# Attention values as the stationary operand in 32-row column strips, with a transposed output

## The diff under test

The values become the stationary operand. Each head's 16 columns of values stand beside 16 columns of zeros, and two heads accumulate into one strip of 32 output rows: features in rows, queries in columns. The probabilities PT are the moving operand, 128 columns. A group of four heads fills two strips, and the order of its heads is 0, 2, 1, 3. The output is already transposed, so `o` and its transposes go; instead the inverse row sums, spread over 16 columns per head, are transposed (`t_rinv`) and VectorE multiplies the evicted strips by them. The row sums of groups 0 and 1 come from the accumulator of the exponentials on ScalarE, those of groups 2 and 3 from a reduction on VectorE. The eviction to `oT` leaves ScalarE. On TensorE the fourth score matmul of a batch stands directly behind the third.

```diff
-        vaug = [sb(f"vaug{i}", [S, NH, HD + 1]) for i in range(2)]
+        vpad = [sb(f"vpad{i}", [S, NH // 2, 3, HD]) for i in range(2)]
...
-            def t_o(b):
-                wait(pe, z["norm_done"], b * G + G)
-                wait(pe, z["lg_done"], b)
-                of = o[:].rearrange("q h d -> q (h d)")
-                for c in range(C):
-                    m = pe.transpose(M[0][:, c * S:(c + 1) * S], of[:, c * 128:(c + 1) * 128], ident[:])
-                m.then_inc(z["oT_ready"], 1)
...
-                for n in range(GH):
-                    m = pe.matmul(PB[g % 2][:, n * (HD + 1):(n + 1) * (HD + 1)], PT[g % 2][:, n, :],
-                                  vaug[par][:, g * GH + n, :], start=True, stop=True)
+                first = g * GH % CH
+                for n in (0, 2, 1, 3):
+                    at_row = (first + n) // 2 * 2 * HD
+                    v = vpad[par][:, (g * GH + n) // 2].rearrange("k t d -> k (t d)")[:, n % 2 * HD:(n % 2 + 2) * HD]
+                    m = pe.matmul(PB[g % 2][at_row:at_row + 2 * HD, 0:S], v, PT[g % 2][:, n, :],
+                                  start=(n % 2 == 0), stop=(n % 2 == 1))
                 m.then_inc(z["pv_ready"], 1)
+
+            def t_rinv(b):
+                wait(pe, z["rinv_done"], b + 1)
+                wait(pe, z["lg_done"], b)
+                for c in range(C):
+                    m = pe.transpose(M[0][:, c * S:(c + 1) * S],
+                                     rinv[:, c * 128:(c + 1) * 128], ident[:])
+                m.then_inc(z["rinvT_ready"], 1)
...
                 if tail:
-                    t_o(i - 1)
+                    t_rinv(i - 1)
                     linger(i, last=3)
                 if attn:
                     scores(i, 2)
+                    scores(i, 3)
...
                 if attn:
-                    scores(i, 3)
                     transp(i, 0)
...
                 if first == 0:
                     wait(act, z["max_done"], b * G + (g + 1))
+                    wait(act, z["rinv_done"], b)
                 for n in range(first, last):
-                    m = act.activation(P[:, g, n, :], P[:, g, n, :], ACT.Exp, bias=nmax[:, g, n:n + 1])
+                    summed = rsum[:, g * GH + n:g * GH + n + 1] if g < 2 else None
+                    m = act.activation(P[:, g, n, :], P[:, g, n, :], ACT.Exp, bias=nmax[:, g, n:n + 1], accum_out=summed)
...
-                if tail:
-                    evac(two(oT), M[0][:, 0:C * S], "oT_ready", "oT_done", i - 1, "x1_ready", i - 1)
...
-            def norm(b, g):
+            def sums(b, g):
+                wait(dve, z["exp_done"], b * G + (g + 1))
+                dve.tensor_reduce(out=rsum[:, g * GH:(g + 1) * GH], in_=P[:, g], axis=AX.X, op=ALU.add)\
+                    .then_inc(z["sum_done"], 1)
+
+            def inverse(b):
+                wait(dve, z["exp_done"], b * G + 2)
+                wait(dve, z["sum_done"], (b + 1) * 2)
+                wait(dve, z["rinvT_ready"], b)
+                wait(dve, z["lg_ready"], b)
+                dve.reciprocal(rinv.rearrange("q (h d) -> q h d", d=HD),
+                               rsum[:].unsqueeze(2).broadcast_to([S, NH, HD])).then_inc(z["rinv_done"], 1)
+
+            def evac(b, g):
                 wait(dve, z["pv_ready"], b * G + (g + 1))
-                pvo = PB[g % 2][:, 0:GH * (HD + 1)].rearrange("q (n d) -> q n d", d=HD + 1)
-                dve.reciprocal(rsum[:, g % 2, :], pvo[:, :, HD]).then_inc(z["rsum_done"], 1)
-                wait(dve, z["rsum_done"], b * G + (g + 1))
-                wait(dve, z["oT_ready"], b)
-                dve.tensor_tensor(out=o[:, g * GH:(g + 1) * GH, :], in0=pvo[:, :, 0:HD],
-                                  in1=rsum[:, g % 2, :].unsqueeze(2).broadcast_to([S, GH, HD]), op=ALU.mult)\
-                    .then_inc(z["norm_done"], 1)
+                if g == 0:
+                    wait(dve, z["x1_ready"], b)
+                rows = slice(g % 2 * 4 * HD, (g % 2 + 1) * 4 * HD)
+                dve.tensor_copy(oT[rows, g // 2, :], PB[g % 2][rows, 0:S]).then_inc(z["evac_done"], 1)
+
+            def norm(b):
+                wait(dve, z["evac_done"], (b + 1) * G)
+                wait(dve, z["rinvT_ready"], b + 1)
+                oTf = oT[:].rearrange("p c t -> p (c t)")
+                dve.tensor_tensor(out=oTf, in0=M[0][:, 0:C * S], in1=oTf, op=ALU.mult).then_inc(z["oT_done"], 1)
...
+                if tail:
+                    evac(i - 1, 3)
+                    norm(i - 1)
                 if within(i, -2):
                     ranked(i - 2)
...
-                    norm(i, 0)
+                    evac(i, 0)
...
-                    norm(i, 1)
+                    evac(i, 1)
+                if attn:
+                    sums(i, 2)
...
-                    norm(i, 2)
+                    evac(i, 2)
+                    sums(i, 3)
+                    inverse(i)
                 if proj:
                     masked(i + 1, 0)
-                if attn:
-                    norm(i, 3)
```

More of the change, by code:

```diff
@@ L111, in adaln_attn_moe @@
         PT = [sb(f"PT{i}", [S, GH, S]) for i in range(2)]
-        rsum = sb("rsum", [S, 2, GH])
-        o = sb("o", [S, NH, HD])
+        rsum = sb("rsum", [S, NH])
         oT = sb("oT", [128, C, S])
@@ L138, in adaln_attn_moe @@
         be = sb("be", [128, E * BE])
+        rinv = x2T[:].rearrange("p c t -> p (c t)")
         table = kM[:].rearrange("p c h t -> p (c h t)")[:, 0:TK * 256].rearrange("c (k p two) -> c k p two", k=TK, two=2)
@@ L197, in adaln_attn_moe @@
         names = ("xa_ready xa_done h_ready h_done q_ready q_done k_ready k_done v_ready v_done scores_ready "
-                 "km_done mask_done max_done exp_done pt_ready pt_done pv_ready rsum_done norm_done oT_ready oT_done "
+                 "km_done mask_done max_done exp_done pt_ready pt_done pv_ready evac_done sum_done rinv_done rinvT_ready oT_done "
                  "x1_ready x1_done x1T_ready x1T_done x2_ready x2_done x2T_ready x2T_done lg_ready lg_done "
@@ L499, in p_xa @@
                 wait(pe, s_early[par], (half + 1) * 48)
+                wait(pe, z["lg_done"], b - 2)
                 wait(pe, z["oT_done"], b - 1)
-                wait(pe, z["lg_done"], b - 2)
                 for c in range(C):
@@ L540, in transp @@
                 wait(pe, z["exp_done"], b * G + (g + 1))
-                wait(pe, z["norm_done"], b * G + (g - 1))
+                wait(pe, z["evac_done"], b * G + (g - 1))
                 for n in range(GH):
@@ L801, in _ @@
             for i in range(2):
-                last = dve.memset(vaug[i][:, :, HD:HD + 1], 1.0)
+                dve.memset(vpad[i][:, :, 1], 0.0)
             dve.memset(one_e[:], 1.0).then_inc(s_init, 1)
@@ L806, in heads @@
             def heads(ap):
-                return ap.rearrange("q (h d) -> q h d", h=NH)
+                return ap.rearrange("q (p e d) -> q p e d", e=2, d=HD)
             def masked(b, g):
@@ L856, in v_out @@
                 wait(dve, z["pv_ready"], (b - 1) * G)
-                dve.tensor_tensor(out=vaug[par][:, :, 0:HD], in0=heads(M[1][:, 0:H]), in1=heads(bv[:]), op=ALU.add)\
+                dve.tensor_tensor(out=vpad[par][:, :, 0:3:2], in0=heads(M[1][:, 0:H]), in1=heads(bv[:]), op=ALU.add)\
                     .then_inc(z["v_done"], 1)
```

## The program it belongs to

```python
q = (h @ Wq.T + bq).reshape(B, S, nh, hd)      # B=16, S=128, nh=16, hd=16
k = (h @ Wk.T + bk).reshape(B, S, nh, hd)
v = (h @ Wv.T + bv).reshape(B, S, nh, hd)
scores = jnp.einsum('bqhd,bkhd->bhqk', q, k) * scale
scores = jnp.where(causal, scores, jnp.finfo(scores.dtype).min)
attn = jax.nn.softmax(scores, axis=-1)
o = jnp.einsum('bhqk,bkhd->bqhd', attn, v).reshape(B, S, H)
return o @ Wo.T + bo
```

## Baseline

| | us |
|---|---|
| median of 3 runs (594.2 to 595.43) | 594.73 |
| the profiled execution | 594.68 |
| its span, first to last instruction | 592.9 |
| TensorE matmuls, busy in the span | 547.2 |
| VectorE busy | 391.6 |
| ScalarE busy | 244.4 |
| 115.0 to 185.9 us: TensorE busy of 70.9 | 70.9 |
| the same stretch: VectorE | 44.5 |
| the same stretch: ScalarE | 39.5 |
| one step, from the transposes of `o` (line 453) at 185.93 to those of the next at 203.06 | 17.1 |

### One profiled run, no edit

The page is one execution under the profiler, slowest core; times in us unless marked ns, Lnnn a source line. Parts: engine busy times, 40 slices in busy tenths (PEclk is TensorE's granted clock), DMA queues, the critical chain, the costliest instruction groups (busy, mean ns, idle before and its releaser), DMA issues.

```text
span 592.9 us, 11606 instructions
## 1 busy us (share of the span) xinstructions
PE 547.2 (92%) x2870; PEld 378.1 (64%) x2871; DVE 391.6 (66%) x1099; ACT 244.4 (41%) x705; POOL 293.1 (49%) x275
## 2 busy tenths in 40 slices
PE   9999999999999999999989999999999999999300
PEld 4777777888777788877435666666666666666200
DVE  0556665555666655567415788888888888888376
ACT  2565555566555555665203333333333333333100
POOL 2321455544445554445435666666666667664200
PEclk9999999999999999999989999999999999999755
DMA  6704765645656444433012222222222222221399
GB/s 203 239 26 129 144 135 87 135 133 114 129 135 144 127 86 134 127 104 129 19 28 71 88 86 91 84 85 88 87 90 83 87 85 90 88 88 58 111 410 370
DMA packets 39319, 70.42 MB, mean 119 GB/s; under 512 B 9906, under 2 KB 25266, under 8 KB 39282
## 3 DMA queue, kind: packets, MB, share of 16 engines
q1 hardware_dynamic: 29666, 49.39, 29.8%
q0 software_dynamic: 9632, 20.79, 11.2%
HBM read 53.18 MB, written 17.24 MB: 119 GB/s over the span
## 4 chain that ended last, share of the span: by engine, by line
PE 89%; DMA 4%; SPq 2%; DVE 2%; issue 1%; ACT 1%; POOL 0%; POOLq 0%; DVEq 0%; ACTq 0%
PE bank L667 23%; PE bank L682 11%; PE bank L550 9%; PE bank L536 9%; PE bank L520 5%; PE bank L543 5%; PE bank L437 3%; PE bank L513 3%; PE bank L675 3%; PE bank L660 3%; PE bank L461 3%; PE bank L475 2%; PE bank L527 2%; PE bank L514 2%; DMA We<-y_rows 2%; SPq L352 2%
## 5 line engine op out<-in xcount | busy, mean ns | idle before, releaser
L667 PE MATMUL bank<-We,PT 128*128 x316 | 148.8, 593 | 0.3 <-ACT PT L777 0.3
L379 POOL TENSOR_TENSOR kM<-kT,small 128x1024 f32<-128x1024 f32 x32 | 60.0, 1896 | 136.1 <-ACT kT L730 136.1
L419 POOL DMA_INDIRECT y_rows<-WqT,WkT x79 | 79.3, 1004 | 62.6 <-DVE WqT L1009 36.7
L717 ACT ACTIVATE P<-P,nmax 128x128 f32<-128x128 f32 x256 | 82.7, 394 | 5.8 <-DVE nmax L817 5.3
L682 PE MATMUL bank<-We,PT 128*128 x316 | 81.5, 380 | 1.5 <-ACT PT L790 1.5
L999 DVE TENSOR_TENSOR P<-bank,be 128x512 f32<-128x512 f32 x79 | 54.6, 691 | 39.8 <-PE bank L667 39.5
L777 ACT ACTIVATE PT<-bank 128x256 f32<-128x256 f32 x79 | 30.3, 384 | 122.2 <-PE bank L660 122.2
L667 PEld LDWEIGHTS bank<-We,PT 128*128 128x128 f32 x316 | 53.9, 190 | 38.3 <-issue 38.3
L388 POOL DMA_INDIRECT slot_table<-pairs,slot_row x64 | 62.1, 971 | 28.3 <-issue 21.8
L550 PEld LDWEIGHTS bank<-vaug,PT 128*128 128x128 f32 x512 | 62.2, 192 | 11.4 <-ACT PT L724 11.3
L536 PE MATMUL bank<-kM,qT 128*128 128x512 f32 x128 | 66.5, 603 | 0.0
(11 more groups left out here) (118 smaller groups left out, 820.6 us busy)
## 6 DMA issues: line engine op xcount, KB each, us to landing
We<-in_experts SPq DMA_DIRECT2D x16, 768.0 KB, 6.5
We<-y_rows SPq DMA_DIRECT2D x8, 1024.0 KB, 11.8
be<-in_expert_biases SPq DMA_DIRECT2D x16, 384.0 KB, 9.2
W<-in_W SPq DMA_DIRECT2D x16, 256.0 KB
xT<-in_xT SPq DMA_DIRECT2D x16, 128.0 KB
xrow<-in_x SPq DMA_DIRECT2D x16, 128.0 KB
b<-in_b SPq DMA_DIRECT2D x16, 128.0 KB
out_rows<-x SPq DMA_DIRECT2D x16, 128.0 KB, 5.3
```

Source lines behind the costliest of these rows:

```text
L379: pool.tensor_tensor(out=kM[:, c], in0=kT[:, c, :].unsqueeze(1).broadcast_to([128, CH, S]), in1=kmask[:].unsqueeze(2).broadcast_to([128, C ...
L419: pool.indirect_dma_start(out=y_rows, out_offset=bass.IndirectOffsetOnAxis(ap=row_of[:, t:t + 1], axis=0), in_=yb[t % 2][:], in_offset=Non ...
L667: m = pe.matmul(GU[par][:], xgT[par][:, c * 128:(c + 1) * 128], We[:, bass.ds(e * WE + c * 2 * D, 2 * D)], start=(c == 0), stop=(c == C - 1))
L717: m = act.activation(P[:, g, n, :], P[:, g, n, :], ACT.Exp, bias=nmax[:, g, n:n + 1])
```

## Forecast, written ahead of the run

TensorE's time per 17.1 us attention batch was taken as the bound. The product groups were a draw (3.4 against 3.38 us a batch), and side gains of perhaps 0.15 us a batch, 2.5 us in all, gave 592 us, 577 to 609.

## Timing with the edit

Slower: a run takes 3.2% more time than it did.

The changed kernel takes 613.96 us (median of 4 runs, 613.19 to 615.13); the kernel before, on the same chip, 595.08 us (594.2 to 596.21). The ratio is 1.0324, with a 95% interval of 1.0303 to 1.0344: slower by 18.9 us. The profiled execution has a span of 611.4 us, and the granted clock is 1.00 of full speed through the batch stage, as before.

A forecast was written before the change was run, and what follows sets the result against it.

The forecast's parts named there:

- TensorE sets the time in the attention, and VectorE counts only if it is late.: In the 16 attention batches, TensorE's matmuls set the 17.1 us batch; VectorE and ScalarE count only if too late.
- VectorE's additions delay the maxima by about a microsecond, and most of that is absorbed.: VectorE's two 0.68 us reductions, inverse, product and four evictions, less four normalizations, delay maxima about 1 us, mostly absorbed.
- The inverse: VectorE's inverse of the row sums in each batch, listed among its added work with no time of its own.
- A group of the products of probabilities and values costs as much as before.: TensorE's group comes to 0.85 us, 3.4 a batch against 3.38: a draw; side effects gain perhaps 0.15 us a batch.
- going in and out of the narrow shape: Change of matmul shape around each TensorE group of products, costing about 0.29 us on top of 0.56 us.
- The two strips run at once, because the heads alternate between them.: In a TensorE group, order A A B B A A B B overlaps only unlike neighbours: about five turns, 0.56 us.
- the forecast's way of counting: Eight records of a group at 0.11 us each, where neighbours of unlike strips overlap, leaving about five turns, 0.56 us.
- The way to a slower time is that the strips do not overlap, 616 us.: Each TensorE group takes 0.89 + 0.29 us, 21 us more over 64 groups; slower by over 0.2% had chance 0.42.

## Afterwards

### Why the prediction was wrong

The forecast was 592 us, the measured time 613.96 us, 18.9 us above the kernel before. The main cause is VectorE's unbroken run of work between the router's logits and the add that makes `x1`, for which TensorE's next projection waits. From that projection to the next logits TensorE needs another 8.98 us, and the two pieces one after the other are the batch. VectorE's run grew from 7.45 to 9.30 us a batch, mostly by the reciprocal over 256 columns (1.75 us) and one of the two new reductions (0.68 us); what else was added and taken away there made it 0.6 us shorter. With the reciprocal shortened to 16 columns and a copy the kernel took 600.74 us; with only the reduction inside the run left out 605.06 us; with the equal reduction in VectorE's idle time left out 615.22 us. A batch went from 17.12 to 18.38 us. From the first logits to the fourteenth that made 16.5 us, and the last two batches took 2.6 us more; the first logits came 1.1 us earlier.

*TensorE sets the time in the attention, and VectorE counts only if it is late.* True of the kernel before. But the slack was 0.4 to 0.6 us, not read, and the change put VectorE beyond it.

*VectorE's additions delay the maxima by about a microsecond, and most of that is absorbed.* This is the step that failed. The first maximum of a batch came 1.7 us later (it ended 5.87 us behind the logits instead of 4.16), and 1.26 us a batch were lost. The inverse went unpriced, as one item in a list beside the reductions. Before the change the trace had two kinds of VectorE's reciprocals, from PSUM and from SBUF:

```profile
L826 DVE RECIPROCAL rsum<-bank 128x4 f32<-128x4 f32 x44 | 7.9, 180 | 25.9 <-PE bank L550 24.8
L899 DVE RECIPROCAL einv<-esum 128x1 f32<-128x1 f32 x13 | 2.0, 153 | 0.0
```

From 153 ns for 1 column to 180 ns for 4, the slope is 9 ns a column. It is uncertain because the sources differ, but as an estimate it gives over 2 us for 256 columns; 1.75 us was measured, 6.3 ns a column between 16 and 256 columns. The Trainium skill, page "VectorE: DVE Perf Modes", section "First, the fixed hardware budget", says that the reciprocal runs as a repeated, iterative division. In keeping with that, a copy to as many columns took 0.47 us; the number of repeats was not tested. And VectorE's idle time, which was to absorb the rest, lies between the add for `x1` and the next logits, none of it in the run that mattered.

*A group of the products of probabilities and values costs as much as before.* Mis-sized, on the good side. A group was put at 0.56 us for eight records plus 0.29 us for going in and out of the narrow shape. Part of that price was a reading of the kernel before: that the weight load behind the 16-column matmuls started only after they had ended. By the rows it started at 187.53 us, 0.07 us before their end at 187.60. In the changed kernel a group took 0.56 us from start to start instead of 0.80 or 0.89; what stood ahead of it lengthened by about 0.09 us in all four places, and what stood behind it by 0.02 to 0.03 us. So going in and out cost some 0.11 us, and by these differences an estimate of the gain is 0.7 us a batch, not 0.15. It did not shorten the kernel, since the wait for VectorE's run came in its place. By this estimate some 11 us over 16 batches were to be had, had VectorE kept up; no run here reaches that.

*The two strips run at once, because the heads alternate between them.* The 0.56 us came out as forecast, but not by that reason: with the heads strip by strip (0, 1, 2, 3, in a kernel with the short reciprocal) a group also took 0.56 us, where the forecast's way of counting gives seven turns, 0.77 us. The Trainium skill, page "TensorEngine Tiling (Array Packing)", section "Tiling Modes", says that different tiles can load and multiply in parallel; in these runs the alternation adds nothing. That the figure was met is luck.

*The way to a slower time is that the strips do not overlap, 616 us.* That time is close to the measured one, but by another road: the products became faster, and the time was lost in the waits for VectorE.

### What to carry to other kernels

Before work moves to an engine with idle time, find which of its stretches has no idle time and who waits for the end of it: a 0.68 us reduction per batch cost nothing ahead of a wait, and an equal one inside such a stretch 8.9 us of the total. Price each new operation by its own kind and width; a reciprocal is best taken on the few distinct values and spread afterwards, which gave 13.2 us back here. And when the engine that sets the time gets faster, add up the loop through the other engines (here VectorE's run and then TensorE's piece): the gain ends where that loop takes over.

### What the runs showed of the hardware

- On 128 partitions a VectorE reciprocal in 32 bits took 0.25 us for 16 columns and 1.75 us for 256, a copy to 256 columns with a spread source 0.47 us.
- Eight matmul records with a 128x32 stationary operand and 128 moving columns took 0.56 us in both orders of the heads; in the kernel before, eight with a 128x128 operand and as many moving columns took 0.89 us. Four with a 128x16 operand in one place took 0.52 us (197.82 to 198.34 in the changed kernel), 0.13 us each, so fewer columns alone do not make a record short. Why the strips are that fast was not tested.
- On ScalarE an exponential of 128x128 with an accumulator is followed by a read of 0.19 us, and the next began 0.39 us after it instead of 0.29 us.
- VectorE's update of a 16-column sum, which the diff leaves alone, took 0.56 us in the kernel before (at 186.06) and 0.16 us in the changed one (at 197.67). Its place against the other engines' work differs; the cause was not tested.
- With the long reciprocal added to the kernel before, TensorE stood idle for 1.1 to 1.3 us in a batch; in three of thirteen batches its granted clock then fell to 0.50, as from 202.5 to 205.0 us, and the batch took 1.5 us longer than the others.
